# Four rounds of four units instead of six runs of two or three, and a new issue order for SyncE

**Profile.** How to read it: one execution, slowest core, us unless ns; L and a number is a source line. 1 busy time by engine, 2 the same in 40 slices (tenths; PEclk the granted TensorE clock), 3 DMA queues, 4 the chain that set the end, 5 groups by cost and what they waited for, 6 DMA issues and landing times.

```text
span 727.1 us, 25703 instructions
## 1 busy us (share of the span) xinstructions
PE 695.6 (96%) x10916; PEld 557.6 (77%) x10916; DVE 657.3 (90%) x811; ACT 604.0 (83%) x774; POOL 470.0 (65%) x832
## 2 busy tenths in 40 slices
PE   4599999999999999999999999999999999999995
PEld 3377887888888788887878887778888778888763
DVE  5789999999999999999999998999899999999994
ACT  4488888888888888889888888888888888888893
POOL 4836677666668766667866666876666776666612
PEclk9599999999999999999999999999999999999998
DMA  5867778776867876676777676777677687766720
GB/s 181 180 143 154 156 162 177 175 166 153 167 149 162 187 174 158 147 172 153 169 179 168 154 157 155 161 186 174 154 153 169 146 179 175 172 154 136 155 66 15
DMA packets 176306, 114.39 MB, mean 157 GB/s; under 512 B 54848, under 2 KB 165440, under 8 KB 176192
## 3 DMA queue, kind: packets, MB, share of 16 engines
q1 hardware_dynamic: 176192, 112.75, 69.3%
HBM read 81.27 MB, written 31.46 MB: 155 GB/s over the span
## 4 chain that ended last, share of the span: by engine, by line
PE 82%; DVE 13%; DMA 2%; issue 2%; ACT 1%; POOL 0%; SPq 0%; POOLq 0%
PE up L742 33%; PE msg L762 30%; DVE z L618 11%; PE p L723 4%; PE p L705 2%; PE p L706 2%; PE p L778 2%; PE p L779 2%; PE p L712 2%; PE p L710 2%; PE p L785 1%; PE p L791 1%; PE p L771 1%; DMA select<-in_pattern 1%; ACT g L493 1%
## 5 line engine op out<-in xcount | busy, mean ns | idle before, releaser
L618 DVE TENSOR_TENSOR z<-up,rwa 128x1024 f32<-128x1024 f32 x512 | 595.7, 1216 | 47.0 <-PE up L742 44.1
L493 ACT ACTIVATE g<-z 128x1024 f32<-128x1024 f32 x512 | 534.6, 1064 | 99.4 <-DVE z L618 90.3
L742 PE MATMUL up<-gmov,lsta 114*128 114x512 f32 x1024 | 302.8, 422 | 11.1 <-DMA lsta<-store_s 6.9
L762 PE MATMUL msg<-g,wsel 128*32 128x129 f32 x8192 | 266.6, 276 | 1.8 <-ACT ms L475 0.7
L742 PEld LDWEIGHTS up<-gmov,lsta 114*128 114x128 f32 x1024 | 182.8, 196 | 86.9 <-issue 35.4
L762 PEld LDWEIGHTS msg<-g,wsel 128*32 128x32 f32 x8192 | 213.4, 109 | 36.1 <-issue 22.0
L401 POOL TENSOR_TENSOR vpe<-mv,eps 128x2 f32<-128x2 f32 x32 | 6.2, 195 | 174.1 <-DVE mv L601 174.1
L345 POOL TENSOR_TENSOR nt<-nt,ve 128x128 f32<-128x128 f32 x93 | 42.8, 460 | 7.3
L329 POOL TENSOR_TENSOR ab_hl<-ab,ab_hl 128x512 fp32r<-128x512 f32 x32 | 41.4, 1293 | 2.6
L346 POOL TENSOR_TENSOR nt<-newton_c,nt 128x128 f32<-128x128 f32 x93 | 37.2, 401 | 7.3
L344 POOL TENSOR_TENSOR nt<-y 128x128 f32<-128x128 f32 x93 | 37.2, 400 | 4.9
(11 more groups left out here) (107 smaller groups left out, 675.6 us busy)
## 6 DMA issues: line engine op xcount, KB each, us to landing
gmov<-store_ab SPq DMA_DIRECT2D x64, 512.0 KB, 5.7
xin<-in_xw SPq DMA_DIRECT2D x32, 576.0 KB, 7.0
store_ab<-ab_hl SPq DMA_DIRECT2D x32, 512.0 KB, 3.6
gmov<-store_ab SPq DMA_DIRECT2D x64, 256.0 KB, 6.1
store_s<-s_hl SPq DMA_DIRECT2D x32, 256.0 KB, 2.6
lsta<-store_s SPq DMA_DIRECT2D x128, 64.0 KB
out_x<-outs SPq DMA_DIRECT2D x32, 128.0 KB, 3.9
store_r<-rT SPq DMA_DIRECT2D x32, 64.0 KB, 1.8
```

Source lines behind the costliest of these rows:

```text
L493: nc.scalar.activation(g[:, slot, :, 0:D], z[:, slot], ACT.Gelu).then_inc(g_done, 1)
L618: nc.vector.tensor_tensor(z[:, u % Z_RING], up[k.unit(u) % U_RING][:], rv.unsqueeze(2).to_broadcast([128, TILES, D]), ALU.mult).then_inc(z ...
L742: last = nc.tensor.matmul(up[n % U_RING][:, 4 * par:4 * par + 4, :].rearrange("q t f -> q (t f)"), selector[:, h], gmov[pair][0:K_ROWS, 2 ...
L762: last = nc.tensor.matmul(msg[32 * c:32 * c + 32, 0:D + 1], ws[:, at0:at0 + 32], g[:, u % Z_RING, tile, 0:D + 1], start=(u % 8 == 0 and tl ...
```

**Starting point.**

| what | before |
|---|---|
| median of 3 runs (lowest to highest) | 729.96 us (729.48 to 732.33) |
| profiled execution: its time, its span | 729.32 us, 727.1 us |
| TensorE matmul busy | 695.6 us (96%) |
| TensorE weight load busy | 557.6 us (77%) |
| VectorE busy | 657.3 us (90%) |
| ScalarE busy | 604.0 us (83%) |
| GpSimd busy | 470.0 us (65%) |
| chain that ended last | PE 82%, DVE 13%, DMA 2%, issue 2%, ACT 1% |
| granted TensorE clock, mean | 0.981 |

**Reference program.**

```python
def mlp(x, W1, b1, g, beta, W2, b2):          # H = D = 128
    h = x @ W1 + b1
    h = (h - mean(h)) * rsqrt(var(h) + 1e-5) * g + beta
    return gelu(h) @ W2 + b2

edge_feat = concat(slots[:, :, None], slots[:, None])      # (128, 64, 64, 256)
edge_out  = mlp(edge_feat, We1, be1, ge, bge, We2, be2)
messages  = einsum('bij,bijd->bid', adj * (1 - eye), edge_out)
out = slots + mlp(concat(slots, messages), Wn1, bn1, gn, bgn, Wn2, bn2)
```

**Change tried.** TensorE's order within a quad becomes four rounds of four units. In each round some small products may stand ahead of the first U product (`products_ahead`), others stand between the third and the fourth U product (`products_within`), and the weighted sum of the round before (64 matmuls) comes at the end. The small products of a quad are spread anew over the rounds; the transposed n1 of the node MLP and its output product come later than before (rounds 0 and 1 of the second quad after). ScalarE's and VectorE's small operations move to other units, some of ScalarE's ahead of a GELU instead of behind it. SyncE issues the store of the deviations ahead of the output's store, and the loads of the next quad's products and deviations (`load_g`, `load_s`, first pair) ahead of r's store and load.

```diff
 GS = 132
-RUNS = ((0, 3), (3, 6), (6, 8), (8, 11), (11, 14), (14, 16))
-RUN_LAG = 1
+ROUNDS, ROUND = 4, 4
 U_RING = 3
 Z_RING = 8
...
@@ -294,14 +293,15 @@
                 if k.exists():
                     load_g(k, 1)
                     load_s(k, 1)
+                if (k + 1).exists():
+                    store_std(k + 1)
                 if (k - 2).exists():
                     store_out(k - 2)
                 if (k + 1).exists():
-                    store_std(k + 1)
+                    load_g(k + 1, 0)
+                    load_s(k + 1, 0)
                     store_rT(k + 1)
                     load_r(k + 1)
-                    load_g(k + 1, 0)
-                    load_s(k + 1, 0)
                 if (k + 3).exists():
                     load_x(k + 3)
                 if (k + 2).exists():
@@ -517,27 +517,27 @@
 
             def iteration(k):
                 for u in range(UNITS):
-                    if k.exists():
-                        if u == 0 and k.c == 0:
-                            act.wait_ge(ones_done, 1)
-                        edge_gelu(k, u)
-                    if u == 1 and (k - 1).exists():
-                        copy_messages(k - 1, 1)
-                    if u == 3 and (k + 2).exists():
-                        copy_abT(k + 2)
-                    if u == 5:
+                    if u == 7:
                         if (k + 1).exists():
                             act.wait_ge(rT_full, (k + 1).count())
                         if (k - 1).exists():
                             copy_mT(k - 1)
                         if (k + 1).exists():
                             copy_rT(k + 1)
+                    if u == 15 and (k - 1).exists():
+                        node_gelu(k - 1)
+                    if k.exists():
+                        if u == 0 and k.c == 0:
+                            act.wait_ge(ones_done, 1)
+                        edge_gelu(k, u)
+                    if u == 1 and (k + 2).exists():
+                        copy_abT(k + 2)
+                    if u == 3 and (k - 1).exists():
+                        copy_messages(k - 1, 1)
                     if u == 10 and k.exists():
                         copy_messages(k, 0)
                     if u == 11 and (k + 2).exists():
                         copy_ab(k + 2, p[:])
-                    if u == 13 and (k - 1).exists():
-                        node_gelu(k - 1)
 
             schedule(iteration)
 
@@ -673,11 +673,11 @@
                 for u in range(UNITS):
                     if k.exists():
                         scale(k, u)
-                    if u == 0 and k.c == 0:
+                    if u == 5 and k.c == 0:
                         dve.wait_ge(fold_full, 1)
                         nc.vector.tensor_copy(wc[:], p[:, 0:D])
                         nc.vector.tensor_copy(v_r[:], p[:, D:2 * D]).then_inc(fold_done, 1)
-                    if u == 2 and (k - 2).exists():
+                    if u == 5 and (k - 2).exists():
                         finish(k - 2)
                     if u == 10:
                         if (k + 2).exists():
@@ -805,44 +805,52 @@
             variances(Quad(1), p[:, 256:384])
             pe.wait_ge(gmov_const, 2)
 
+            def fold_weights():
+                pe.wait_ge(w2_loaded, 16)
+                pe.wait_ge(fold_in, 1)
+                nc.tensor.matmul(p[:, 0:D], w2[:, WE2T:WE2T + D], wn1[:, 1], start=True, stop=True)
+                nc.tensor.matmul(p[:, D:2 * D], w2[:, BE2_BC:BE2_BC + D], wn1[:, 1], start=True,
+                                 stop=True).then_inc(fold_full, 1)
+
             def iteration(k):
-
                 nxt, two, prev, old = (k + 1).exists(), (k + 2).exists(), k - 1, k - 2
-                for run, (first, end) in enumerate(RUNS):
-                    for u in range(first, end):
-                        if k.exists():
-                            if k.unit(u) == 1:
-                                pe.wait_ge(ab_done, 2)
-                            if k.unit(u) == 2:
-                                pe.wait_ge(rT_done, 1)
-                            u_product(k, u)
-                    if run == 0 and k.c == 0:
-                        pe.wait_ge(w2_loaded, 16)
-                        pe.wait_ge(fold_in, 1)
-                        pe.wait_ge(ve_done, 2)
-                        nc.tensor.matmul(p[:, 0:D], w2[:, WE2T:WE2T + D], wn1[:, 1], start=True, stop=True)
-                        nc.tensor.matmul(p[:, D:2 * D], w2[:, BE2_BC:BE2_BC + D], wn1[:, 1], start=True,
-                                         stop=True).then_inc(fold_full, 1)
-                    if run == 0 and old.exists():
-                        node_output(old)
-                    if run == 1 and two:
+
+                def products_ahead(r):
+
+                    if r == 0 and old.exists():
+                        if nxt:
+                            pe.wait_ge(ab_done, (k + 1).count())
+                        transpose_n1(old)
+                    if r == 2:
                         if old.exists():
                             pe.wait_ge(out_done, old.count())
                         elif k.c == 0:
                             pe.wait_ge(fold_done, 1)
                         else:
-                            pe.wait_ge(ab_done, (k + 1).count())
-                        feature_products(k + 2)
-                    if run == 2:
-                        if two:
                             pe.wait_ge(abT_done, (k + 2).count())
-                        elif old.exists():
-                            pe.wait_ge(out_done, old.count())
                         if prev.exists():
                             transpose_messages(prev)
                         if nxt:
                             transpose_r(k + 1, p[:, 256:384])
-                    if run == 3:
+
+                def products_within(r):
+
+                    if r == 0 and two:
+                        if old.exists():
+                            pe.wait_ge(g2_done, old.count())
+                        elif k.c == 0:
+                            pe.wait_ge(ve_done, 2)
+                        else:
+                            pe.wait_ge(ab_done, (k + 1).count())
+                        feature_products(k + 2)
+                    if r == 1:
+                        if two:
+                            pe.wait_ge(abT_done, (k + 2).count())
+                        if k.c == 0:
+                            fold_weights()
+                        if old.exists():
+                            node_output(old)
+                    if r == 2:
                         if prev.exists():
                             pe.wait_ge(mT_done, prev.count())
                         if nxt:
@@ -851,18 +859,27 @@
                             node_hidden(prev)
                         if two:
                             variances(k + 2, p[:, 256:384])
-                    if run == 4 and two:
+                    if r == 3 and two:
                         if prev.exists():
                             pe.wait_ge(h_read, prev.count())
                         pe.wait_ge(ve_done, (k + 2).count())
                         node_products(k + 2, p)
-                    if run == 5 and prev.exists():
-                        if two:
-                            pe.wait_ge(ab_done, (k + 2).count())
-                        transpose_n1(prev)
-                    of, run_of = (k, run - RUN_LAG) if run >= RUN_LAG else (prev, run - RUN_LAG + len(RUNS))
-                    if of.exists():
-                        weighted_sum(of, run_of)
+
+                for r in range(ROUNDS):
+                    products_ahead(r)
+                    for u in range(ROUND * r, ROUND * r + ROUND):
+                        if u == ROUND * r + ROUND - 1:
+                            products_within(r)
+                        if k.exists():
+                            if k.unit(u) == 1:
+                                pe.wait_ge(ab_done, 2)
+                            if k.unit(u) == 2:
+                                pe.wait_ge(rT_done, 1)
+                            u_product(k, u)
+                    if r >= 1 and k.exists():
+                        weighted_sum(k, r - 1)
+                    elif r == 0 and prev.exists():
+                        weighted_sum(prev, 3)
 
             schedule(iteration)
 
```

More of the change, by code:

```diff
@@ L82, in unit_count, with round_count @@
         return self.unit(u) + 1
-    def run_count(self, r):
-        return self.c * len(RUNS) + r + 1
+    def round_count(self, r):
+        return self.c * ROUNDS + r + 1
 def schedule(iteration):
@@ L374, in select_weights @@
                 if (k - 2).exists():
-                    pool.wait_ge(sum_done, (k - 2).run_count(5))
+                    pool.wait_ge(sum_done, (k - 2).round_count(3))
                 w = xin[:, k.ring(X_RING), :, XW:XW + 64]
@@ L470, in copy_messages @@
             def copy_messages(k, pair):
-                act.wait_ge(sum_done, k.run_count(3 * pair + 2))
```

(11 more changed lines are left out.)

**Estimate beforehand.** The prediction took TensorE and VectorE, waiting for each other, as the bound, with a floor of about 686 us if VectorE never waited. It summed 730 - 29.6 + 16 = 716 us, 717 with a slightly longer end, range 699 to 734.

**Outcome.** Change in run time: +1.4%.

The changed kernel takes 740.07 us (median of 4 runs, 738.38 to 741.71) where the kernel before takes 729.9 (median of 4 runs). The ratio is 1.0136, with a 95% interval of 1.0117 to 1.0154: slower by 1.4%, outside the predicted range. The profiled execution of the changed kernel took 741.71 us, its span is 739.4 us.

What follows compares the result with a forecast made beforehand.

Steps and rivals of the forecast that it cites:

- Most of the 29.6 us: TensorE's weight loads wait 29.6 us for VectorE to free a PSUM buffer, 0.9 us a quad; most should go.
- Fewer gaps between a weighted sum and a U product: TensorE: 0.20 us gaps fall from six to four a quad, 13 us in all; four new turns take this back.
- New waits on ScalarE: Hidden product behind ScalarE's copies, feature products behind the node GELU: 0.2 to 0.3 us each, 16 us in all.
- SyncE's order costs nothing: SyncE's new issue order was given no cost, since r was said to have most of a quad to land.
- The way to the other side: Small product within a round waits for ScalarE's copy, VectorE runs dry: 1.0 us more a quad, about 749 us; slower 0.21.
- The 1.16 us a scaling: VectorE holds about three units, 3 x 1.16 us, when the sums begin; estimated from its 93% share.
- the predicted sum: Whole kernel: 730 - 29.6 + 16 = 716 us, and 717 with a slightly longer end.

**Why the prediction was wrong.**

The main cause: the feature products, which the change moved to the start of a quad, wait for the load of x (a quad's inputs, 576 KB), which the same change made later. In the profiled execution TensorE's matmuls wait 26.8 us for it, 26 times, and the idle time of the weight loads ahead of these products grew from 9.6 to 46.0 us. Two runs show that this wait is the loss: with the feature products moved behind the first round's weighted sum, 4.6 us after the quad's first U product instead of 2.0, and ScalarE's copy of them a unit later, the kernel took 726.05 us; with x loaded a quad earlier into a fifth buffer it took 724.54 us. The wait for x was 1.4 and 1.0 us in them. The changed kernel takes 740.07 and the kernel before 729.9.

Point by point, against what was predicted:

- Most of the 29.6 us that weight loads waited for VectorE to free a PSUM buffer should go. Right: 8.4 us are left in the changed kernel, and 6.0 us with x in time.
- Fewer gaps between a weighted sum and a U product should save 13 us, and the small products that now stand between U products should take this back, a net of nothing. About right: ahead of the sums the idle time grew by 10.6 us, from 36.1 to 46.7 us in the changed kernel. A sum that follows a U product directly, as it does now, starts 0.36 us after it in the trace, where after the transposes it was 0.17 us.
- New waits on ScalarE should cost 0.5 us a quad, 16 us in all. Too high: the feature products' wait for the node GELU is 7.5 us in all with x in time, and the hidden product's wait for ScalarE's copies stays at 0.8 us, as before.
- "SyncE's order costs nothing, since r has most of a quad to land." This is the step that failed, and with it the sum, which has no term for a DMA. (r is a quad's reciprocal deviations, 64 KB that SyncE stores to DRAM and reloads.) r has not most of a quad: in one quad its store was issued 7.9 us ahead of the first scaling that needs it, where a quad takes 20.9 us (12.4 us in the kernel before). It does land in time, with next to no slack. But the issue order is also a queue of waits: SyncE may not issue x's load before r's store has landed, and with the product loads ahead of it that store takes 4.9 us instead of 1.8 us. So x is issued 3.7 us later against the quad's first U product, and the feature products want it 2.9 us earlier. Of 10.8 us of lead 4.1 us were left, and x needs 4.0. The prediction counted the waits that the moved products put on ScalarE and never asked which DMA feeds them.
- The way to the other side was to be a small product that waits for ScalarE's copy, 749 us. The side was right, the giver of the wait was not, so that the time came within 9 us of it is luck.
- The 1.16 us a scaling, called an estimate from VectorE's 93% share, do not come from that share: 0.93 of 21.36 us over 16 units is 1.24, and the profile has 1.22 us for one. Nothing else in the sum hangs on it.

Neither part of the change alone makes the feature products wait for x. The SyncE order on the old six runs took 727.66 us, ratio 0.9966 (0.9951 to 0.9982): there the feature products come late enough. The rounds with the old SyncE order took 782.36 us, and with only r's store and load put back ahead of the product loads 778.8 us: there the wait for x was 1.6 and 1.7 us, but the product loads are late and U products wait. (The mean granted TensorE clock was 0.965 in the profile of the latter and 0.979 in that of the changed kernel, so a part of these 39 us is the clock.) x's load put ahead of r's store gave 747.75 us, since that store then landed 7.0 us after its issue and VectorE waited 56.8 us for r. All three transfers pass one queue in SyncE's order (the profile has one, q1, for 112.75 of 114.39 MB), and the last has to pay.

The Trainium skill bears on this in its page "DMA: Bandwidth & Descriptors". The section "Queues, rings and completion order" says that each DMA engine takes descriptors in the order of its ring. The trace agrees: 64 KB of r landed 1.8, 4.9 or 7.0 us after issue, by what stood ahead. The section "Anatomy of one DMA — SWDGE (gpsimd) path", which describes DMAs that GpSimd issues, says that a wait for a semaphore is spent on the issuing sequencer, ahead of dispatch; the 139.2 us that SyncE waited for r's store before it went on to x agree with that.

With x in time the changed kernel still gains only 5.4 us (724.54 against 729.9), where 717 had been predicted, and the SyncE order alone, on the old six runs, gains 2.6 us against the 730.29 us measured beside it. So the predicted sum also fails by 7.5 us without the wait for x: the 29.6 us were taken off the time in full, 23.6 of them went, and 5.4 arrived. The traces hint at where the rest is: the chain is then 87% TensorE, VectorE waits 40.1 us for U products against 44.1 before, so it still starves, and the idle time that left the U products (86.9 to 68.7 us) came back ahead of the sums (36.1 to 46.0 us) and the feature products (9.6 to 16.4 us). That freeing buffers sooner gains little when TensorE's own work and turns fill the quad is a reading of these rows; no run isolated it.

**What to carry to other kernels.**

When a product is moved to an earlier place, list all its inputs, the DMAs among them, and for each compute the lead from issue to use in the new order; here a lead that fell from 10.8 to 4.1 us was used up although no engine showed a wait for it before. Where one engine issues the DMAs in program order, a store that is waited for before its reload holds up every issue behind it, and large transfers put ahead of it made that wait longer here (1.8 to 4.9 us). A load that depends on nothing recent belongs ahead of such a pair by a whole stage, with one more buffer (724.54 us here), not just ahead of it in the same burst (747.75 us).

**What the runs showed of the hardware.**

- A small store landed later the more stood ahead of it in the queue: 64 KB of r landed in 1.8 us ahead of the product loads, in 4.6 to 4.9 us behind product and deviation loads, and in 7.0 us behind these and 576 KB of x. The 576 KB of x in turn landed in 4.2 us behind r's reload and in 7.0 us behind the product loads.
- In the changed kernel weighted sums that directly follow a U product start after an idle 0.36 us of the weight loads, and U products after a weighted sum start after 0.20 us, as before.
- The granted clock fell behind long waits of TensorE. In the profile of the changed kernel it was 0.98 in the stretches 500 to 600 and 600 to 700 us, where the kernel before had 1.00 in each from 50 to 700 us. In steps of 5 us it is 1.00, that is 2.4 GHz, but for 530 to 540 (0.93, 0.73) and 620 to 630 (0.80, 0.86), which mix 2.4 and 1.2 GHz. Each of the two follows a wait for x, the two longest of the 26: 2.64 us (to 534.16) and 2.25 us (to 622.22); the weighted sums next in line took 2.34 and 3.00 us instead of 1.97. Together that is about 3.4 us of full speed, an estimate from these steps, so a part of what the wait for x cost.
